# Values of chunk 1 from rounded parts, set-up work moved between VectorE and GpSimd, PSUM banks and ScalarE order changed

### What does this kernel compute?

```python
h = layernorm(x)                          # 2048 tokens x 256
q, k, v = h @ Wq.T + bq, ctx @ Wk.T + bk, ctx @ Wv.T + bv
scores = clip(q @ k.T / 4, -50, 50)       # per head, masked keys set to -50
probs = softmax(scores)
delta = rs * ((probs @ v) @ Wo.T + bo)
x = x + layernorm(delta) * gamma + beta
h2 = layernorm(x)
x = x + moe(h2)                           # top-2 of 8 experts, GELU, plus a shared expert
```

### What was edited?

- Values of chunk 1 are computed from rounded parts of the context and of Wv, as those of the later chunks are; VectorE rounds both before the first `attend`, and GpSimd subtracts there too.
- VectorE sets the zeros of `vbd[:, 1]` (semaphore `vbd_next`) and GpSimd sets `ones_bd`; they did each other's before.
- Values from chunk 1 on are written to bank `b_t`, and transposes from chunk 2 on to `b_q`.
- In ScalarE's `attend`, queries of the next chunk are placed after the third and fourth exponentials, and `square_y` of the previous chunk's delta comes before `normalise`. VectorE's `rest_of_ht(c + 2)` stands inside `divide(c)`.

```diff
@@ -163,11 +163,15 @@
         b_lt = b_gt[:, 0:TPG * NE]
 
         def b_v(c):
-            return b_o if c == 1 else b_q
+            return b_t if c else b_q
+
+        def b_th(c):
+            return b_t if c < 2 else b_q
 
         def b_t2(c):
-            return b_gt if c % 2 else b_sg if c else b_t
-
+            return b_gt if c % 2 else b_sg
+
+        vbd_next = sem("vbd_next")
         x0_in, x1_in, x23_in, xr_in = sem("x0_in"), sem("x1_in"), sem("x23_in"), sem("xr_in")
         ident_in, wq_in, wk_in, wv_in = sem("ident_in"), sem("wq_in"), sem("wk_in"), sem("wv_in")
         mask_in, attn_w_in, ffn_w_in = sem("mask_in"), sem("attn_w_in"), sem("ffn_w_in")
@@ -264,7 +268,7 @@
                 if c == 3:
                     sp.wait_ge(v_psum, 2)
                 else:
-                    sp.wait_ge(ctx_lo_ready, c - 3)
+                    sp.wait_ge(ctx_lo_ready, c - 2)
                 load_ctx(c)
 
             for j in range(NCH - 1):
@@ -288,10 +292,12 @@
                     pe.wait_ge(h_ready, c)
                 else:
                     pe.wait_ge(h0_ready, 1)
+                if c > 1:
+                    pe.wait_ge(qt_ready, c - 1)
                 for k in range(KT):
                     for t in range(TPC):
                         o = k * CH + t * P
-                        done = nc.tensor.transpose(b_t[:, o:o + P], h_sb[:, t, k * P:(k + 1) * P],
+                        done = nc.tensor.transpose(b_th(c)[:, o:o + P], h_sb[:, t, k * P:(k + 1) * P],
                                                    ident)
                 done.then_inc(t_psum, 1)
 
@@ -316,12 +322,12 @@
                     pe.wait_ge(ctx_in[1], 16)
                     project(b_k, wk_sb, ctx_sb[:, 1], k_psum)
                 else:
-                    pe.wait_ge(ctx_lo_ready, c - 1)
+                    pe.wait_ge(ctx_lo_ready, c)
                     project_parts(b_k, wk_hi, wk_lo, ctx_hi[:, c % 2], ctx_lo[:, c % 2], k_psum)
 
             def queries(c):
-                pe.wait_ge(vbd_ready, c)
                 if c == 1:
+                    pe.wait_ge(vbd_ready, 1)
                     pe.wait_ge(ht_ready, 2)
                     project(b_q, wq_sb, ht_sb, q_psum)
                 else:
@@ -347,13 +353,14 @@
 
             def values(c, groups=range(BPC // 2)):
 
-                if c > 1:
-                    pe.wait_ge(qt_ready, c)
                 hi, lo, n = ctx_hi[:, c % 2], ctx_lo[:, c % 2], c % 2
+                if c == 1:
+                    pe.wait_ge(w_rest, 1)
+                    pe.wait_ge(ctx_lo_ready, 1)
                 for g in groups:
                     o, keys_of = b_v(c)[:, g * H:(g + 1) * H], slice(g * P, (g + 1) * P)
                     for k in range(KT):
-                        if c < 2:
+                        if c == 0:
                             done = matmul(o, ctx_sb[:, n, k, keys_of], wv_sb[:, k, :], k == 0, k == KT - 1)
                         else:
                             matmul(o, hi[:, k, keys_of], wv_hi[:, k, :], k == 0, False)
@@ -385,6 +392,7 @@
             def denominators(c):
                 if c == 0:
                     pe.wait_ge(bias_ready, 1)
+                    pe.wait_ge(ones_set, 5)
                 for hf in range(KT):
                     for j in range(PPH):
                         done = matmul(b_den[32 * j:32 * j + 32, 0:CH], ones_bd[:, hf, :],
@@ -428,9 +436,6 @@
                 if c:
                     project_out(c - 1)
                 if nxt:
-                    if c == 1:
-                        pe.wait_ge(w_hi_ready, 3)
-                        pe.wait_ge(w_rest, 1)
                     values(c + 1)
                 else:
                     shared_and_gates(0)
@@ -608,7 +613,6 @@
             first_queries()
             pe.wait_ge(k0_ready, 2)
             keys(1)
-            pe.wait_ge(ones_set, 2)
             for c in range(NCH):
                 if c == NCH - 1:
                     pe.wait_ge(ffn_w_in, 16 * 5)
@@ -637,10 +641,10 @@
             def take_ht(c):
                 act.wait_ge(t_psum, c + 1)
                 if c < 2:
-                    nc.scalar.activation(ht_sb[:, :, :].rearrange("p k t -> p (k t)"), b_t[:, :],
+                    nc.scalar.activation(ht_sb[:, :, :].rearrange("p k t -> p (k t)"), b_th(c)[:, :],
                                          ACT.Copy).then_inc(ht_ready, 1)
                 else:
-                    nc.scalar.activation(ht_hi[:, :, :].rearrange("p k t -> p (k t)"), b_t[:, :],
+                    nc.scalar.activation(ht_hi[:, :, :].rearrange("p k t -> p (k t)"), b_th(c)[:, :],
                                          ACT.Copy).then_inc(ht_hi_ready, 1)
 
             def place_q(c, slot, hf, src):
@@ -698,35 +702,29 @@
                 if not nxt:
                     take_h2t(0)
                     take_h2t(1)
-                if 0 < c < NCH - 2:
+                elif c - 1 in DELTA_IN:
+                    square_y(DELTA_IN[c - 1])
+                if c < NCH - 2:
                     normalise(c + 2)
-                elif c == NCH - 2:
+                elif nxt:
                     normalise2(0)
                     normalise2(1)
-                if c == 0:
-                    normalise(2)
-                elif nxt:
-                    take_q(c + 1, (c + 1) % 2)
                 exp(c, 2)
                 exp(c, 3)
-                if c == 0:
-                    take_q(1, 1)
-                    take_k(1)
-                    take_ht(2)
-                    take_v(1)
-                elif nxt:
+                if nxt:
+                    take_q(c + 1, (c + 1) % 2)
                     take_k(c + 1)
+                    if c == 0:
+                        take_ht(2)
                     take_v(c + 1)
+                    if 0 < c < NCH - 2:
+                        take_ht(c + 2)
                 else:
                     square_y(DELTA_IN[c - 1])
                     normalise2(2)
                     normalise2(3)
                     take_logits(0)
                     square_y(DELTA_IN[c])
-                if c in DELTA_IN and c + 1 < NCH - 1:
-                    square_y(DELTA_IN[c])
-                if 0 < c < NCH - 2:
-                    take_ht(c + 2)
 
             def square_y(c):
                 act.wait_ge(p_nm2, c + 1)
@@ -833,7 +831,7 @@
             place_q(0, 0, 0, b_q0[0][:, 0:CH]).then_inc(q0_ready, 1)
             take_v(0, range(1, 2))
             normalise(1)
-            act.wait_ge(vbd_zeros, 2)
+            act.wait_ge(vbd_next, 1)
             for c in range(NCH):
                 attend(c)
             gelu_shared(0)
@@ -860,13 +858,14 @@
 
             def rest_of_ht(c):
                 dve.wait_ge(ht_hi_ready, c - 1)
-                V.tensor_tensor(ht_lo[:, :, :].rearrange("p k t -> p (k t)"), b_t[:, :],
+                V.tensor_tensor(ht_lo[:, :, :].rearrange("p k t -> p (k t)"), b_th(c)[:, :],
                                 ht_hi[:, :, :].rearrange("p k t -> p (k t)").bitcast(f32),
                                 ALU.subtract).then_inc(ht_lo_ready, 1)
 
             def round_ctx(c):
                 dve.wait_ge(ctx_in[c % 2], 16 * (c // 2 + 1))
-                dve.wait_ge(v_psum, c - 1)
+                if c > 1:
+                    dve.wait_ge(v_psum, c - 1)
                 V.tensor_copy(ctx_hi[:, c % 2, :, :], ctx_sb[:, c % 2, :, :]).then_inc(ctx_hi_ready, 1)
 
             def round_projection(hi, w):
@@ -898,6 +897,8 @@
                 V.transpose(ctxn_of.rearrange("p (n r d) -> p n r d", r=2, d=HD),
                             rec[:, :, :, :].rearrange("p h n r -> p (h n) r").unsqueeze(3)
                             .broadcast_to([P, KT * CH // 32, 2, HD])).then_inc(rden_ready, 1)
+                if c + 2 < NCH:
+                    rest_of_ht(c + 2)
                 dve.wait_ge(rden_ready, c + 1)
                 V.tensor_tensor(ctxn_of, b_pv[:, :], ctxn_of, ALU.mult).then_inc(ctxn_ready, 1)
 
@@ -949,18 +950,15 @@
 
             def attend(c):
                 last = c == NCH - 1
-                if c and not last:
-                    rest_of_ht(c + 1)
                 cap(c, 0)
                 if c == 0:
                     round_projection(wk_hi, wk_sb)
                 cap(c, 1)
                 if c == 0:
                     round_projection(wq_hi, wq_sb)
-                    rest_of_projection(1, wk_hi, wk_lo, wk_sb)
-                    rest_of_projection(2, wq_hi, wq_lo, wq_sb)
+                    rest_of_projection(2, wk_hi, wk_lo, wk_sb)
+                    rest_of_projection(3, wq_hi, wq_lo, wq_sb)
                     bias_of_out()
-                    round_projection(wv_hi, wv_sb)
                     round_ctx(2)
                 if last:
                     split_h2t(0)
@@ -1126,18 +1124,15 @@
             done.then_inc(k0_ready, 1)
             dve.wait_ge(x1_in, 16)
             stats_x(1)
-            V.memset(ones_bd[:, :, :], 0.0).then_inc(ones_set, 1)
-            dve.wait_ge(ones_set, 1)
```

(26 more changed lines are left out.)

### What does the profiler show before the change?

One profiled execution on the slowest core, in us unless ns is written; L12 is line 12 of the kernel. 1 busy time (PEld: TensorE's weight loads), 2 busy tenths in 40 slices (PEclk: granted clock), 3 DMA queues, 4 the chain that ended last, 5 costly groups with the idle time before them and its releaser, 6 DMA issues.

```text
span 167.7 us, 4409 instructions
## 1 busy us (share of the span) xinstructions
PE 161.9 (97%) x1694; PEld 135.7 (81%) x1694; DVE 128.8 (77%) x382; ACT 123.5 (74%) x257; POOL 73.8 (44%) x123
## 2 busy tenths in 40 slices
PE   7999999999999989999999999999999999999991
PEld 5887869879888788798787868869887987897890
DVE  0849849989989788798766998889976963795662
ACT  3087698977997789889999699579587958735710
POOL 2351386687381890863862334715260740024000
PEclk9999999999999999999999999999999999999999
DMA  5989630011010010000000000000030012003003
GB/s 182 361 269 345 249 125 4 2 27 39 6 63 4 11 52 4 0 4 0 6 0 4 2 4 0 0 4 0 2 125 0 4 55 70 0 4 124 1 0 125
DMA packets 7220, 9.54 MB, mean 57 GB/s; under 512 B 673, under 2 KB 5153, under 8 KB 7201
## 3 DMA queue, kind: packets, MB, share of 16 engines
q1 hardware_dynamic: 6704, 8.69, 15.4%
q10 hardware_dynamic: 496, 0.59, 1.1%
HBM read 7.18 MB, written 2.10 MB: 55 GB/s over the span
## 4 chain that ended last, share of the span: by engine, by line
PE 84%; DVE 5%; ACT 4%; POOL 3%; issue 2%; POOLq 0%
PE bank L284 41%; PE bank_s L284 22%; PE bank L538 13%; PE bank L294 2%; PE bank L462 2%; PE bank L525 1%; ACT kt_sb L661 1%; ACT qbd L649 1%; PE bank L528 1%; ACT e_sb L689 1%; PE bank L481 1%; POOL ctx_lo L1181 1%; DVE ht_lo L863 1%; ACT sq_sb L735 1%; PE bank_s L538 1%
## 5 line engine op out<-in xcount | busy, mean ns | idle before, releaser
L883 DVE TENSOR_SCALAR p_sb<-e_sb,e_cap 128x512 f32<-128x512 f32 x32 | 20.3, 658 | 4.2 <-ACT e_sb L689 4.1
L689 ACT ACTIVATE e_sb<-bank_s 128x512 f32<-128x512 f32 x32 | 17.5, 604 | 2.7 <-PE bank_s L284 2.6
L284 PE MATMUL bank_s<-qbd,kt_sb 64*128 64x128 f32 x256 | 18.6, 285 | 0.5 <-ACT kt_sb L661 0.4
L661 ACT ACTIVATE kt_sb<-bank,bk_par,const_sb 128x256 f32<-128x256 f32 x30 | 14.8, 606 | 5.1 <-PE bank L284 5.1
L284 PEld LDWEIGHTS bank_s<-qbd,kt_sb 64*128 64x128 f32 x256 | 15.6, 187 | 3.7 <-issue 2.5
L649 ACT ACTIVATE qbd<-bank,bq_place,const_sb 128x256 f32<-128x256 f32 x30 | 14.6, 567 | 4.0 <-PE bank L284 4.0
L284 PE MATMUL bank<-wo_sb,ctxn 128*128 128x256 f32 x64 | 15.8, 390 | 0.0
L777 ACT ACTIVATE g_sb<-bank_s,const_sb 128x512 f32<-128x512 f32 x16 | 10.9, 685 | 6.2 <-PE bank_s L284 6.1
L538 PE MATMUL bank<-wup_hi,gc_hi 128*128 128x256 f32 x60 | 15.0, 286 | 0.0
L538 PE MATMUL bank<-wup_lo,gc_hi 128*128 128x256 f32 x60 | 14.7, 283 | 0.0
L1181 POOL TENSOR_TENSOR ctx_lo<-ctx_sb,ctx_hi 128x512 fp32r<-128x512 f32 x6 | 7.7, 1284 | 15.0 <-DVE ctx_hi L870 11.9
(11 more groups left out here) (176 smaller groups left out, 472.7 us busy)
## 6 DMA issues: line engine op xcount, KB each, us to landing
ctx_sb<-in_ctx_t SPq DMA_DIRECT2D x8, 256.0 KB, 2.7
out_y<-y_sb SPq DMA_DIRECT2D x7, 256.0 KB, 2.2
x_sb<-in_x SPq DMA_DIRECT2D x1, 1024.0 KB, 5.9
x_sb<-in_x SPq DMA_DIRECT2D x1, 512.0 KB, 6.6
wdn_sb<-in_wdn SPq DMA_DIRECT2D x1, 512.0 KB, 6.3
wup_sb<-in_wup SPq DMA_DIRECT2D x1, 512.0 KB, 7.1
bgb_sb<-in_rows_bgb SPq DMA_DIRECT2D x1, 384.0 KB, 5.6
x_sb<-in_x ACTq DMA_DIRECT2D x1, 256.0 KB, 3.6
```

What stands on the lines that cost most here:

```text
L284: return nc.tensor.matmul(o, w, m, start=first, stop=last)
L661: done = nc.scalar.activation(kt_sb[:, hf, :, par, :], src.rearrange("p (b s) -> p b s", s=S), ACT.Identity, bias=bk_par[:, hf, par:par + ...
L689: nc.scalar.activation(e_sb[:, b % 2, :].rearrange("p (h r q) -> p r h q", h=KT, r=2), src[:, b % 2], ACT.Exp, scale=SCORE_SCALE).then_inc ...
L883: V.tensor_scalar(p_sb[:, b, :, :, :].rearrange("p h j s -> p (h j s)"), e_sb[:, b % 2, :], e_cap[:, bass.ds(c * BPC + b, 1)], E_LO, ALU.m ...
```

### How long did it take before?

| | |
|---|---|
| median of 3 executions | 168.11 us (167.92 to 169.0) |
| the profiled execution | 169.5 us, its span 167.7 us |
| TensorE matmul (PE) busy | 161.9 us, 97% |
| VectorE (DVE) busy | 128.8 us, 77% |
| ScalarE (ACT) busy | 123.5 us, 74% |
| GpSimd (POOL) busy | 73.8 us, 44% |
| share of the chain that ended last | PE 84%, DVE 5%, ACT 4%, POOL 3%, issue 2% |

### What did the forecast say?

The prediction took TensorE, busy 97% of the span, to bound the kernel. It summed 168.1 - 0.5 (wait for `ht_lo`) + 0.2 (set-up) = 167.8 us, with 167.0 to 168.7 us as the range to hold 8 times in 10.

### Did it help?

Change in run time: +1.3%.

The changed kernel takes 171.22 us (median of 4 executions, 169.07 to 171.5), the kernel before 168.47 us in the same comparison (167.92 to 169.0). The ratio is 1.013, with a 95% interval of 1.0097 to 1.0163. The change makes the kernel slower by about 1.3%, and the forecast of 167.8 us (167.0 to 168.7) missed it.

The account below looks back on a forecast made before the run.

Parts of the forecast that it names:

- The bound: Whole kernel: TensorE, busy 97% of the span, sets the time; the change can win what its waits are worth.
- The values of chunk 1 win nothing: Chunk 1: 1.99 us of float32 passes become roughly 1.4 us, but TensorE then waits longer for ScalarE's keys: 0 us won.
- The wait for `ht_lo` goes, -0.5 us: After chunk 0: TensorE's single 0.5 us wait behind an early `square_y` should go with the new order: -0.5 us.
- The set-up costs +0.2 us: Set-up: GpSimd's two subtractions and five memsets delay coefficients of chunks 2 and 3; ScalarE's normalisation slips 0.2 to 0.3 us.
- The strongest way to the other side: Coefficients 1 us late, busier ScalarE adds a wait of tenths per chunk: about 169.5 us; slower by over 1%: 0.06.

### Why was the prediction wrong?

The main cause of the measured outcome: GpSimd now subtracts twice ahead of the first `attend`, its operations and VectorE's hold each other up there, and GpSimd's coefficients of chunks 2 and 3, which the normalisation needs, are ready 4.1 us late: they begin 2.4 us late and take 1.7 us longer. VectorE's conversion of the mask took 1.25 us for 0.17 us and a one-number product 1.23 us for 0.15 us, each ending with a subtraction; then one of GpSimd's coefficient operations took 1.85 us for 0.42 us beside VectorE's rounding and subtraction of Wk and Wq. ScalarE waits for the coefficients with exponentials behind them, and TensorE waits 2.9 us for those. With the values of chunk 1 put back to plain float32 and all else changed, the kernel took 167.79 us, and with that part alone added to the kernel before 171.24 us (the kernel before: 168.21 us beside both).

- **The bound.** The forecast took it that TensorE sets the time, and that what it waits is what counts. Right: the loss is in two waits, 2.9 us, which is new, and 1.2 us, which was 0.4 us, in a kernel whose TensorE has 1.3 us less work.
- **The values of chunk 1 win nothing.** The forecast said that 1.99 us of float32 passes become about 1.4 us, and that the saving vanishes into ScalarE's wait for the keys. The time of the products was put too low: in the trace the twelve run from 19.26 to 20.96 us, 1.70 us, so they save 0.3 and not 0.6 us. That nothing is won fits, but in another way than the one given: TensorE stood still for 2.9 us right behind the products, for the capped exponentials. No run isolates the saving.
- **The wait for `ht_lo` goes, -0.5 us.** Right in direction: the wait isn't there after the change, and the stretch from the scores of chunk 1 to the end is 1.06 us shorter. Of that, 0.76 us lies in the one step, from the first to the second scores of chunk 4, in which the wait stood: 4.86 us before, 4.10 us after. The rest is in steps of under 0.1 us per chunk (24 products of keys and queries in 3.01 to 3.05 us, 3.04 to 3.10 us before), which no run explains. The new order is enough to take the wait away: with it and the values of chunk 1 in plain float32 the step took 4.14 us. But it is not the only thing that does. With the old order and only the values of chunk 1 computed from parts, TensorE has no such wait listed either, and the step took 4.50 us. In timed runs, with the values plain again, 0.4 us was left as the gain of all the other parts, with an interval that reaches to none.
- **The set-up costs +0.2 us.** This step failed: it cost 3.9 us in chunk 0. It was summed as a queue on one engine: the two subtractions at 1.28 us each and the memsets, ending at 16.1 us. That queue did end near there, at 16.2 us, though in an execution whose scores of chunk 0 began 0.8 us earlier. What wasn't counted is what the subtractions do to the engine beside them, whose statistics they delay (GpSimd then waited 1.21 us for them), and what that engine then does to the coefficients, which took 4.27 us in place of 2.57 us. With the small mask operations moved out of the subtractions' way and GpSimd's program left alone, chunk 0 was 1.9 us shorter. The coefficients began no earlier there, and took 2.40 us. With the coefficients put ahead of the subtractions, chunk 0 was 2.9 us shorter than with the change as it stands. What each of the two delays costs by itself was not separated further.
- **The strongest way to the other side.** The forecast's main rival, with 0.06 for slower by over 1%, had the right place, late coefficients, with 1 us and 169.5 us. The coefficients were 4.1 us late. That small GpSimd operations cost more than they were taken for came true in part, as one of them met VectorE's work; but the last thing ahead of them was a wait for VectorE and not their own queue, and no new wait in each chunk appeared.

The trace of the kernel before had the sign, outside the rows that the forecast used. Its timeline, same columns as the others:

```profile
20.21 0.97 DVE L883 TENSOR_SCALAR p_sb<-e_sb,e_cap 128x512 f32<-128x512 f32 x2 [0.33 <-ACT e_sb L689]
...
26.06 1.55 POOL L1276 TENSOR_TENSOR w_up<-w_sb,w_hi 64x256 fp32r<-64x256 f32 x2
...
26.86 1.58 DVE L883 TENSOR_SCALAR p_sb<-e_sb,e_cap 128x512 f32<-128x512 f32 x2 [0.39 <-ACT e_sb L689]
```

Two caps of the same shape take 0.97 us alone and 1.58 us under a GpSimd operation. The Trainium skill, SBUF — State Buffer, section Who interferes with whom, says that VectorE and GpSimd share one pair of ports, that casts and operations with two inputs in SBUF (against a GpSimd instruction that reads) can need it, and that whoever holds it does so for its whole instruction, while VectorE operations with at most one input in SBUF, outside its two-port modes, don't need it. By that rule a tiny operation waits for the rest of a subtraction, and the traces agree: 1.25 us for 32 numbers, ending with the subtraction, 0.17 us without one. In these rows the one that starts first keeps its time: the rounding of the context took 0.42 us when it began 0.02 us ahead of a subtraction, which then took 1.52 us, and 1.42 us when it began 0.14 us behind one, which took 1.28 us. They agree as well on what isn't touched: the statistics, with one input, took 1.39 us clear of both subtractions and 1.40 us with three of the four under one.

### What carries over to other kernels?

Before work goes to GpSimd because it stands idle there, look at what VectorE does in the same microseconds: a long GpSimd operation can cost a short VectorE cast or two-input operation that meets it the rest of its own length, and a run of such VectorE operations can hold up a short one of GpSimd. Look for the same shape with two durations in the trace of before. And where an in-order engine waits for something that is only needed later, put that wait behind the work that others wait for: with one normalisation moved behind the exponentials the kernel took 168.63 us, 0.4 us more than the kernel before beside it (168.21 us), where the change had cost 2.75 us, and the coefficients were still 3.5 us late.

### What did the runs show of the hardware?

In these traces, one execution of each kernel, a VectorE memset of 128x1024 float32 didn't hold GpSimd up when nothing that clashes came behind it, and did when a cast did. With the values of chunk 1 plain, so that no cast stands behind the memset of 9.85 us, GpSimd's small operation at 9.87 us took 0.19 us. In the changed kernel, whose memset is followed by the rounding of Wv, the same operation took 1.22 us, and it ended with the cast (11.01 beside 10.96 us), not with the memset:

```profile
9.77 0.91 DVE L1127 MEMSET vbd<- 128x1024 f32 x1 [0.16 <-issue]
9.79 1.22 POOL L1163 TENSOR_SCALAR ve<-mv 128x2 f32<-128x2 f32 x1 [2.50 <-DVE mv L856]
...
10.60 0.36 DVE L872 CAST wv_hi<-wv_sb 128x512 fp32r<-128x512 f32 x1
```

The same 1.22 us stand in the kernel in which ScalarE normalises chunk 2 later and in the one with the coefficients ahead of the subtractions. It looks as if a queued cast claims the way ahead of its own start; that is a reading of these rows and wasn't tested by itself.

The kernels in which the two engines clash also spread wider. The kernel before with only the values of chunk 1 from parts took 170.29, 170.38, 172.1 and 172.26 us, and the changed kernel 169.07 us once and 171.17 to 171.5 us three times, while the changed kernel with these values plain stayed within 167.59 to 168.22 us. Which meetings differ between one execution and the next stays open, and so does whether the clash is the reason for the spread.
